# Convolution products of four channel groups moved among the state steps of a state-space layer

## The chip, the cores and the metric

The kernel runs on one core of one Trainium2 chip. The metric is the device time of one execution in microseconds (us), as the median of several runs. TensorE is called PE below and its weight loader PEld; DVE is VectorE, ACT is ScalarE, POOL is GpSimd, and SP is the queue that issues most of the DMAs. TensorE's clock has two levels here, 1.2 and 2.4 GHz; the profile gives the granted clock as a share of the upper one, so 0.50 is 1.2 GHz.

## The reference, cut to what matters

The model is a state-space layer beside a mixture of experts, then an attention beside another mixture of experts. The change touches the state-space layer alone. Its input x has 8 sequences of 1024 tokens with 256 channels, and each channel d has a state h of 16 numbers:

```
h = einsum('dnm,bdm->bdn', A, h) + Bm * x_t
y_t = einsum('dn,bdn->bd', Cm, h) + Dm * x_t
```

Everything after it (a normalization, a GELU, an output matrix, two expert layers) uses y as it comes.

## The kernel before, in words

The sequence is cut into 8 blocks of 128 tokens (TB = 8, P = 128), so that there are NT = 64 blocks over the 8 sequences. The 256 channels form NG = 32 groups of CG = 8. Inside a block the recurrence is a convolution: y is a lower-triangular Toeplitz matrix of 128 x 128 per channel times the block's inputs. Across blocks, the state at the start of a block is carried on by a chain of steps.

**State steps** (L1142 to L1148). Block state c+1 comes from block state c, one after the other, for c = 1 to 6. A step is 64 products, 32 groups in two halves of 64 rows, with weights of 64 x 64 (`vb`) and a moving operand of 64 x 8 (`hs`), all into bank 5. Each float32 product is two PE instructions, so a step has 128. VectorE then adds the block's own part (L1714) and so makes `hs` for the next step: PE waits on the semaphore `states`, VectorE on `step_ps`.

**Outputs** (`out_pair`, L1150 to L1164). For each group, one product of 128 x 512 spreads the block states over the tokens (L1157, from `vst` and `hb`, opening the accumulation in bank 6 or 7), and eight products, one for each channel of the group, add the convolution (L1161, weights `th`, 128 x 128, moving operand 64 columns of `xn`). `hb` is made by VectorE (`spread`, L1723), `vst` is copied by ScalarE (`copy_v`, L841), and ScalarE stores the bank when the group is done (`store_y`, L846). Two `hb`, two `vst` and two banks are used in turn: `hb` and `vst` of group g wait for the semaphore `y_ps` to count group g-2, and the bank waits for `y_done`.

**Toeplitz tiles** (L433 to L440). `th` has TR = 4 buffers of 512 KB. SP loads groups 0 to 3 into them as soon as the kernels stand in DRAM (L435), and then, in a loop, group g+4 into the buffer of group g when `y_ps` has counted group g. `th_in0` to `th_in3` count the landings. After the loop SP waits for `y_ps` to count all 32 groups (L442) and for `rows_stored` (L443), and then loads the first rows of the experts (L446).

**GpSimd's queue** (L584 to L595). At the same time GpSimd issues 128 indirect DMAs that bring token rows to their experts, and 8 for padding, in an order with due times written by hand: DMA number 53 + 6m waits for the count m + 1 of `step_ps` (L582). When all have landed it raises `rows_stored`.

The banks 0 to 3 are idle from the state steps to the end of the outputs. The code that waits and works in one step:

```
for c in range(1, TB - 1):
    pe.wait_ge(sem("states"), c + 1)
    for g in range(NG):
        for r in halves:
            last = nc.tensor.matmul(bank[5][r, ...], vb[r, g, P:], hs[r, g, :, c], ...,
                                    tile_position=(r.start, r.start))
    last.then_inc(sem("step_ps"), 1)
```

Each matmul with a `tile_position` of this kind uses a quarter of the array (tiles of 64 x 64); the products of the outputs use all of it (128 x 128).

Of the kernel before, what the change touches and what calls it, by code (L numbers as in the profile page):

```python
# [34 lines left out]
def bass_ssm_moe_then_attention_moe(  # L35
# [5 lines left out]
    ALU, ACT, AX = mybir.AluOpType, mybir.ActivationFunctionType, mybir.AxisListType  # L41
    ds = bass.ds
# [4 lines left out]
    NT = NB * TB  # L47
    N = NB * S
    ST = A_in.shape[1]
    CG = P // ST  # L50
    NG = D // CG
    DK = D // P
    E, _, I = wg_in.shape
    H = w1_in.shape[2]
    HK = H // P
# [7 lines left out]
    TR = 4  # L63
# [18 lines left out]
    with ctx:  # L82
        def sb(name, shape, dt=f32, c=ctx):
            return c.enter_context(nc.sbuf_tensor(name, shape, dt))

        def pb(name, shape, dt=f32, c=ctx):
            return c.enter_context(nc.psum_tensor(name, shape, dt))
# [5 lines left out]
        def sem(name):  # L93
            if name not in sems:
                sems[name] = ctx.enter_context(nc.semaphore(name))
            return sems[name]
# [47 lines left out]
        yb = sb("yb", [P, NT, D])  # L144
# [10 lines left out]
        xn = sb("xn", [P, NT, ROW], f32, cX)  # L155
# [42 lines left out]
        th = sb("th", [P, TR, CG, P], f32, cS)  # L198
        vst = sb("vst", [P, 2, P], f32, cS)
        hb = sb("hb", [P, 2, CG, NT], f32, cS)  # L200
# [96 lines left out]
        bank = [pb(f"bank{i}", [P, 512]) for i in range(8)]  # L297

        def view(i, pat, **k):
            return bank[i][:, :].rearrange(pat, **k)  # L300
# [83 lines left out]
        def _(sp):  # L384
# [4 lines left out]
            with nc.allow_non_contiguous_dma(reason="small"):  # L389
# [43 lines left out]
                toep = bass.AP(kpad.tensor, 0, [[CG * 2 * P, NG], [1, P], [2 * P, CG], [1, P]])  # L433
                for r in range(TR):
                    sp.dma_start(th[:, r, :, :], toep[r]).then_inc(sem(f"th_in{r}"), 16)  # L435
                with sp.Fori(1, NG // TR) as t:
                    for r in range(TR):

                        sp.wait_ge(sem("y_ps"), t * TR + (r - TR + 1))
                        sp.dma_start(th[:, r, :, :], toep[ds(t * TR + r, 1)].rearrange("o s l i -> s (o l) i")).then_inc(sem(f"th_in{r}"), 16)  # L440
# [310 lines left out]
        def _(act):  # L751
# [84 lines left out]
            def copy_v(g, r):  # L836

                if not isinstance(g, int) or g >= 2:
                    act.wait_ge(sem("y_ps"), g - 1)
                    act.sem_inc(sem("act_passed"), 1)  # L840
                nc.scalar.activation(vst[:, r:r + 1, :], vv[:, ds(g, 1), 0:P], ACT.Copy).then_inc(sem("vst"), 1)  # L841

            def store_y(g, r):
                act.wait_ge(sem("y_ps"), g + 1)
                act.sem_inc(sem("act_passed"), 1)
                nc.scalar.activation(yb[:, :, ds(g * CG, CG)], view(6 + r, "p (l i) -> p i l", l=CG), ACT.Copy).then_inc(sem("y_done"), 1)  # L846

            for r in range(2):
                copy_v(r, r)
            with act.Fori(0, NG // 2 - 1) as t:  # L850
                for r in range(2):
                    copy_v(t * 2 + (r + 2), r)
                    store_y(t * 2 + r, r)
            for r in range(2):
                store_y(NG - 2 + r, r)
# [160 lines left out]
        def _(pe):  # L1016
# [113 lines left out]
            for c in range(NG // GC):  # L1130
                if c >= 4:
                    pe.wait_ge(sem("gt"), c - 3)
                for g in range(GC * c, GC * c + GC):
                    for q in range(P // QT):
                        o = (g - GC * c) * 2 * NT
                        last = nc.tensor.matmul(bank[3 + c % 4][q * QT:(q + 1) * QT, o:o + 2 * NT].rearrange("p (t o) -> p t o", o=2),
                                                pt[:, g, q * QT:(q + 1) * QT], xn[:, :, g * CG + 2 * q:g * CG + 2 * q + 2],
                                                start=True, stop=True, tile_position=(0, q * QT), skip_group_check=True)
                last.then_inc(sem("g_ps"), 1)

            pe.wait_ge(sem("gt"), NG // GC)
            for c in range(1, TB - 1):  # L1142
                pe.wait_ge(sem("states"), c + 1)
                for g in range(NG):
                    for r in halves:
                        last = nc.tensor.matmul(bank[5][r, g * NB:(g + 1) * NB], vb[r, g, P:], hs[r, g, :, c], start=True, stop=True,
                                                tile_position=(r.start, r.start), skip_group_check=True)
                last.then_inc(sem("step_ps"), 1)  # L1148

            def out_pair(u, h2):  # L1150
                t = u * 2 + h2
                for r in range(2):
                    pe.wait_ge(sem("vst"), t * 2 + (r + 1))
                    pe.wait_ge(sem("hb"), t * 2 + (r + 1))
                    if not isinstance(t, int) or t:
                        pe.wait_ge(sem("y_done"), t * 2 + (r - 1))
                    nc.tensor.matmul(bank[6 + r][:, :], vst[:, r, :], hb[:, r, :, :].rearrange("p l i -> p (l i)"),  # L1157
                                     start=True, stop=False, skip_group_check=True)
                    pe.wait_ge(sem(f"th_in{2 * h2 + r}"), u * 16 + 16)
                    for l in range(CG):  # L1160
                        last = nc.tensor.matmul(bank[6 + r][:, l * NT:(l + 1) * NT], th[:, 2 * h2 + r, l, :],  # L1161
                                                xn[:, :, ds(t * 2 * CG + (r * CG + l), 1)].rearrange("p i o -> p (i o)"),
                                                start=False, stop=(l == CG - 1), skip_group_check=True)
                    last.then_inc(sem("y_ps"), 1)  # L1164

            for h2 in range(2):
                out_pair(0, h2)
            with pe.Fori(1, NG // TR) as u:
                for h2 in range(2):
                    out_pair(u, h2)  # L1170
# [11 lines left out]
            for kd in range(DK):  # L1182
                for m in range(DK):
                    last = nc.tensor.matmul(bank[7][:, kd * D:(kd + 1) * D], raws[1][:, m, kd * P:(kd + 1) * P], waT[:, m, :],
                                            start=(m == 0 and kd == 0), stop=(m == DK - 1), skip_group_check=True)
# [890 lines left out]
```

## Time and profile before

| what | value |
|---|---|
| median of 3 runs | 1564.04 us (1560.18 to 1567.31) |
| the profiled execution's own time | 1567.04 us |
| its span, first to last instruction | 1565.4 us |
| around the span | 1.64 us |
| mean granted clock of TensorE | 0.954 |
| busy share of the span | PE 92%, PEld 79%, DVE 68%, POOL 54%, ACT 41% |

A busy share is an average over stages that have different limits. What a change is worth is read from the stage where it stands, here the stretch from about 166 to 306 us: the state steps, then the outputs. Idle time of an engine that is not the bottleneck costs nothing.

### The profile page before, as it was taken

Reading aid. Unit: us, or ns where it says so; the run is one execution under the profiler, and the core shown is the slowest. Engines: PE = TensorE matmul, PEld = TensorE weight load, DVE = VectorE, ACT = ScalarE, POOL = GpSimd, SP = SyncE. Lnnn points to the kernel's source line nnn. Section 1 sums busy time; section 2 is a strip of 40 time slices with the busy share of each in tenths; the row PEclk is TensorE's granted clock in tenths of the full one; section 3 lists DMA queues with packets and bytes.
Section 4 is the critical chain, followed back from the end, with each engine's and each line's share of the span. In section 5 each row is a group of like instructions: output and inputs, shape, how many; then the busy total and the mean of one; then the engine's idle time right before and its main releaser. Section 6 shows DMA issues by size and latency. Waiting matters only on the chain.

```text
span 1565.4 us, 34406 instructions
## 1 busy us (share of the span) xinstructions
PE 1447.3 (92%) x11142; PEld 1235.1 (79%) x11144; DVE 1061.7 (68%) x2605; ACT 634.9 (41%) x1442; POOL 849.8 (54%) x789
## 2 busy tenths in 40 slices
PE   6788899999999989998639999999999999999996
PEld 6677888777777766666428899889988989988995
DVE  5665112257777667888777777869786786977763
ACT  4855113346666557776423222322322332232231
POOL 2117776446666633777744645555564555646432
PEclk8999669999999999999869999999999999999998
DMA  6623759965555544667386534353442434345310
GB/s 189 232 88 107 215 155 279 239 196 166 194 183 177 182 160 152 229 210 225 134 236 153 114 72 112 72 102 78 103 97 63 90 81 116 81 98 116 69 47 36
DMA packets 233761, 220.95 MB, mean 141 GB/s; under 512 B 111564, under 2 KB 191572, under 8 KB 233640
## 3 DMA queue, kind: packets, MB, share of 16 engines
q1 hardware_dynamic: 188360, 118.63, 30.1%
q0 software_dynamic: 41168, 100.43, 19.9%
q8 instruction: 78, 1.28, 0.4%
q10 hardware_dynamic: 4112, 0.26, 0.2%
q14 instruction: 43, 0.35, 0.1%
HBM read 133.14 MB, written 87.84 MB: 141 GB/s over the span
## 4 chain that ended last, share of the span: by engine, by line
PE 51%; DVE 8%; issue 2%; ACT 1%; DMA 0%; POOL 0%; DVEq 0%; SPq 0%; ACTq 0%; POOLq 0%
PE bank L1419 23%; PE bank L1406 23%; DVE xn L1847 2%; PE bank L1312 1%; PE bank L1307 1%; DVE yb L1858 1%; DVE est L1818 1%; PE bank L1295 1%; DVE yb L1873 1%; PE bank L1321 1%; PE bank L1360 1%; DMA yl<-expert_rows 0%; PE bank L1286 0%; DVE oh L1888 0%; DVE qa L1885 0%
## 5 line engine op out<-in xcount | busy, mean ns | idle before, releaser
L994 ACT ACTIVATE hf<-bank,b1c 128x512 f32<-128x512 f32 x256 | 176.3, 689 | 448.6 <-PE bank L1406 356.2
L1419 PE MATMUL bank<-w2h,hTl 128*128 128x256 f32 x1024 | 290.4, 284 | 0.0
L1419 PE MATMUL bank<-w2l,hTh 128*128 128x256 f32 x1024 | 290.3, 284 | 0.0
L1419 PE MATMUL bank<-w2h,hTh 128*128 128x256 f32 x1024 | 290.3, 284 | 0.0
L2008 DVE TENSOR_TENSOR hTl<-hf,hTh 128x512 fp32r<-128x512 f32 x256 | 238.8, 933 | 8.8
L706 POOL DMA_INDIRECT out_dram<-fp,idxu x128 | 132.3, 1034 | 187.5 <-DVEq L2024 156.1
L698 POOL DMA_INDIRECT fp<-out_dram,idxu x128 | 144.0, 1125 | 161.6 <-issue 99.8
L1406 PE MATMUL bank<-fTh,w1h 128*128 128x512 f32 x512 | 206.3, 403 | 27.0 <-DVE fTl L1999 24.8
L1406 PE MATMUL bank<-fTl,w1h 128*128 128x512 f32 x512 | 203.7, 398 | 0.0
L608 POOL DMA_INDIRECT expert_rows<-ey,eidx x136 | 143.7, 1057 | 109.3 <-DVE ey L1774 72.3
L1406 PE MATMUL bank<-fTh,w1l 128*128 128x512 f32 x512 | 202.6, 396 | 0.0
L1419 PEld LDWEIGHTS bank<-w2l,hTh 128*128 128x128 f32 x1024 | 196.9, 192 | 1.4
L1419 PEld LDWEIGHTS bank<-w2h,hTh 128*128 128x128 f32 x1024 | 196.9, 192 | 1.4
L1419 PEld LDWEIGHTS bank<-w2h,hTl 128*128 128x128 f32 x1024 | 196.9, 192 | 0.0
L2007 DVE CAST hTh<-hf 128x512 fp32r<-128x512 f32 x256 | 135.4, 529 | 62.9 <-ACT hf L994 56.4
L588 POOL DMA_INDIRECT dispatched<-xn,slot_u x128 | 126.9, 991 | 68.5 <-issue 43.7
L643 POOL DMA_INDIRECT dispatched<-xn,slot x128 | 126.0, 985 | 57.8 <-issue 35.3
L1221 PE MATMUL bank<-wgu,eT 128*128 x544 | 142.1, 384 | 0.3 <-issue 0.2
L1406 PEld LDWEIGHTS bank<-fTh,w1h 128*128 128x128 f32 x512 | 97.5, 190 | 49.4 <-issue 25.1
L1406 PEld LDWEIGHTS bank<-fTl,w1h 128*128 128x128 f32 x512 | 97.2, 190 | 24.8
L1221 PEld LDWEIGHTS bank<-wgu,eT 128*128 128x128 f32 x544 | 102.5, 191 | 17.8 <-issue 4.4
L1406 PEld LDWEIGHTS bank<-fTh,w1l 128*128 128x128 f32 x512 | 97.4, 190 | 21.6
(299 smaller groups left out, 2604.9 us busy)
## 6 DMA issues: line engine op xcount, KB each, us to landing
er<-dispatched SPq DMA_DIRECT2D x34, 518.0 KB
th<-conv_kernels SPq DMA_DIRECT2D x32, 512.0 KB, 5.8
yl<-expert_rows SPq DMA_DIRECT2D x16, 1024.0 KB, 7.7
fq<-dispatched SPq DMA_DIRECT2D x128, 128.0 KB, 3.8
turned_rows<-xt SPq DMA_DIRECT2D x32, 256.0 KB, 2.4
xr<-in_L_attn_x_dram SPq DMA_DIRECT2D x16, 512.0 KB, 4.0
out_dram<-yb SPq DMA_DIRECT2D x8, 1024.0 KB, 7.0
wr<-in_L_ffn_w_dram POOLq DMA_DIRECT2D x14, 512.0 KB, 6.8
```

The lines of the kernel that those rows point to most:

```text
L588: nc.gpsimd.indirect_dma_start(disp, bass.IndirectOffsetOnAxis(ap=slot_u[:, i, k:k + 1], axis=0), xn[:, i, :], None).then_inc(sem("dispatc ...
L608: nc.gpsimd.indirect_dma_start(yexp, bass.IndirectOffsetOnAxis(ap=eidx[:, r, a, :], axis=0), ey[:, r, a, :], None).then_inc(sem(f"e_out{r} ...
L643: nc.gpsimd.indirect_dma_start(disp, bass.IndirectOffsetOnAxis(ap=slot1[:, i, k:k + 1], axis=0), xn[:, i, :], None).then_inc(sem(f"seconds ...
L698: nc.gpsimd.indirect_dma_start(fp[:, par, j, :], None, o_rows, bass.IndirectOffsetOnAxis(ap=idxu[:, par, j, :], axis=0), bounds_check=N - ...
L706: nc.gpsimd.indirect_dma_start(o_rows, bass.IndirectOffsetOnAxis(ap=idxu[:, par, j, :], axis=0), fp[:, par, j, :], None, bounds_check=N - ...
L994: nc.scalar.activation(hf[:, j % 2, :], bank[2 + j % 2][:, :], ACT.Relu, bias=b1c[:, ds(e, 1), j]).then_inc(sem("hf"), 1)
L1221: last = nc.tensor.matmul(bank[2 + r][:, 0:2 * I], eT[:, r, k, :], w.rearrange("p o i -> p (o i)"), start=(k == 0), stop=(k == DK - 1))
L1406: last = nc.tensor.matmul(o[:, :], wt[r][:, k, w:w + P], xx[:, k, :], start=first, stop=(k == DK - 1 and xx is fTl))
L1419: last = nc.tensor.matmul(o, x, y[r][:, j, :], start=(j == 0 and i == 0 and a % 2 == 0), stop=(j == HK - 1 and i == 2), skip_group_check=True)
L1847: y.mark(v.scalar_tensor_tensor(out=row, in0=yl[:, r, a, k, :], scalar=gates[:, n * 4 + a, k:k + 1], in1=row, op0=ALU.mult, op1=ALU.add))
L2007: u.run(v.tensor_copy(hTh[:, j, :], hf[:, j % 2, :]))
L2008: v.tensor_tensor(hTl[:, j, :], hf[:, j % 2, :], hTh[:, j, :], ALU.subtract).then_inc(sem("h_lo"), 1)
```

## The change

The 32 convolution products of groups 0 to 3 leave the outputs and are issued by PE among the state steps 2 to 6 (`early_products`): one after each of the groups 7, 15 and 23 of a step, and up to four after the step's last product. They open the accumulation in the banks 0 to 3, one bank for a group. When the last product of a buffer of `th` is issued, `th_early` counts it, and SP loads the tiles of groups 4 to 7 into the four buffers on that count. In the outputs the groups 0 to 3 are left with the product of 128 x 512 alone (`out_early`), which closes the accumulation, and ScalarE stores them from banks 0 to 3. Groups 4 to 31 are as before.

```diff
@@ sync
-                with sp.Fori(1, NG // TR) as t:
+                for r in range(TR):
+                    sp.wait_ge(sem("th_early"), r + 1)
+                    sp.dma_start(th[:, r, :, :], toep[TR + r]).then_inc(sem(f"th_in{r}"), 16)
+                with sp.Fori(2, NG // TR) as t:
@@ scalar
-            def store_y(g, r):
+            def store_y(g, r, b=6):
...
-                nc.scalar.activation(yb[:, :, ds(g * CG, CG)], view(6 + r, ...
+                nc.scalar.activation(yb[:, :, ds(g * CG, CG)], view(b + r, ...
...
-            with act.Fori(0, NG // 2 - 1) as t:
+            for t in range(TR // 2):
+                for r in range(2):
+                    copy_v(t * 2 + (r + 2), r)
+                    store_y(t * 2 + r, r, 2 * t)
+            with act.Fori(TR // 2, NG // 2 - 1) as t:
@@ tensor
+            early = [(r, l) for r in range(TR) for l in range(CG)]
+            def early_products(k):
+                for r, l in early[:k]:
+                    if l == 0:
+                        pe.wait_ge(sem(f"th_in{r}"), 16)
+                    ins = nc.tensor.matmul(bank[r][:, l * NT:(l + 1) * NT], th[:, r, l, :],
+                                           xn[:, :, r * CG + l:r * CG + l + 1].rearrange("p i o -> p (i o)"),
+                                           start=(l == 0), stop=False, skip_group_check=True)
+                    if l == CG - 1:
+                        ins.then_inc(sem("th_early"), 1)
+                del early[:k]
             for c in range(1, TB - 1):
                 pe.wait_ge(sem("states"), c + 1)
                 for g in range(NG):
                     for r in halves:
                         last = nc.tensor.matmul(bank[5][r, g * NB:(g + 1) * NB], ...
+                    if c > 1 and g in (7, 15, 23):
+                        early_products(1)
                 last.then_inc(sem("step_ps"), 1)
+                if c > 1:
+                    early_products(4)
+            early_products(len(early))
+            def out_early(g):
+                r = g % 2
+                pe.wait_ge(sem("vst"), g + 1)
+                pe.wait_ge(sem("hb"), g + 1)
+                nc.tensor.matmul(bank[g][:, :], vst[:, r, :], hb[:, r, :, :].rearrange("p l i -> p (l i)"),
+                                 start=False, stop=True, skip_group_check=True).then_inc(sem("y_ps"), 1)
...
-            for h2 in range(2):
-                out_pair(0, h2)
+            for g in range(TR):
+                out_early(g)
```

## Rows read from the trace of the kernel before

**Rows 1.** The page: TensorE's granted clock in 40 equal slices, in tenths.

```profile
PEclk8999669999999999999869999999999999999998
```

**Rows 2.** Windows by stage: length, busy us (instructions) by engine, clock, DMA share, GB/s.

```profile
172.97:211.52 38.55, 34.98 (x640) 34.51 (x640) 3.08 (x5) 0.00 (x0) 29.11 (x32) 0.50 0.40 135
...
212.40:226.00 13.60, 13.60 (x46) 10.50 (x47) 1.80 (x3) 1.59 (x4) 10.32 (x11) 0.50 0.49 154
...
229.70:305.38 75.68, 75.41 (x505) 61.58 (x504) 18.70 (x27) 22.06 (x55) 45.67 (x45) 1.00 0.99 259
```

**Rows 3.** Windows of line 1146 (state steps): length, PE, PEld, clock, DMA share, GB/s.

```profile
166.45:168.00 1.55, 1.55 (x54) 1.55 (x55) 1.00 1.18 261
172.97:179.97 7.00, 7.00 (x128) 6.90 (x128) 0.50 0.81 261
```

**Rows 4.** Timeline, a state step: start, us, engine, operation, count, idle before, releaser.

```profile
180.69 6.90 PEld L1146 LDWEIGHTS bank<-hs,vb 64*64 64x64 f32 x128 [0.81 <-DVE hs L1714]
```

**Rows 5.** Timeline of the outputs, PE: groups 0, 1 and 4.

```profile
212.36 2.05 PE L1157 MATMUL bank<-hb,vst 128*128 128x512 f32 x2 [1.53 <-DVE hb L1723]
214.20 3.52 PE L1161 MATMUL bank<-xn,th 128*128 128x64 f32 x16
217.52 2.01 PE L1157 MATMUL bank<-hb,vst 128*128 128x512 f32 x2
...
227.89 1.99 PE L1161 MATMUL bank<-xn,th 128*128 128x64 f32 x16
229.70 1.04 PE L1157 MATMUL bank<-hb,vst 128*128 128x512 f32 x2
230.58 1.65 PE L1161 MATMUL bank<-xn,th 128*128 x13
```

**Rows 6.** Timeline of the outputs, DVE and ACT: what a finished group releases.

```profile
230.04 0.69 DVE L1723 TENSOR_TENSOR hb<-hs,mask 128x512 f32<-128x512 f32 x1 [2.00 <-PE bank L1161]
...
230.09 0.31 ACT L841 ACTIVATE vst<-vv 128x128 f32 x1 [1.89 <-PE bank L1161]
...
230.30 0.58 ACT L846 ACTIVATE yb<-bank 128x512 f32 x1
```

**Rows 7.** Timeline and windows where TensorE changes its tile, at 1.2 GHz.

```profile
35.42 1.97 PE L1027 MATMUL bank<-ident,xn 128*128 128x128 f32 x8
...
36.76 0.64 PE L1027 MATMUL bank<-ident,xn 128*128 128x128 f32 x2
...
35.42 1.57 PEld L1027 LDWEIGHTS bank<-ident,xn 128*128 128x128 f32 x8 [0.38 <-issue]
37.32 1.12 PEld L1069 LDWEIGHTS bank<-ub,vb 64*64 64x64 f32 x20 [0.33 <-issue]
...
34.40:37.30 2.90, 2.89 (x24) 2.21 (x24) 2.87 (x14) 1.99 (x5) 0.00 (x0) 0.50 0.54 179
```

**Rows 8.** Windows and timeline of two places where the clock rises.

```profile
55.60:58.80 3.20, 2.98 (x24) 2.19 (x24) 0.76 (x3) 2.75 (x9) 0.00 (x0) 0.50 0.56 204
58.90:62.00 3.10, 2.54 (x56) 2.21 (x58) 3.06 (x10) 2.96 (x7) 0.00 (x0) 1.00 0.65 207
...
817.73 0.77 PE L1406 MATMUL bank<-fTh,w1h 128*128 128x512 f32 x1 [24.76 <-DVE fTl L1999]
...
823.41 0.40 PE L1406 MATMUL bank<-fTh,w1l 128*128 128x512 f32 x1
```

**Rows 9.** Timeline, GpSimd's DMA number 83; then the waits of SP's queue, 140 to 312 us.

```profile
219.01 0.96 POOL L588 DMA_INDIRECT dispatched<-xn,slot_u  x1 [0.30 <-issue]
...
SPq L446 <- PE bank L1161: 5.9, 1, 5.9
SPq L443 <- POOLq L595: 4.6, 1, 4.6
```

**Rows 10.** Line 435, the first four Toeplitz tiles: starts and landing.

```profile
L435 SPq DMA_DIRECT2D th<-conv_kernels x4: 2338/2480/5547, 158.5 to 168.9; - x4
...
DMA to landing us min/median/max: 10.7/11.0/13.5
```

More of the change, by code:

```diff
@@ L841, in copy_v @@
                 nc.scalar.activation(vst[:, r:r + 1, :], vv[:, ds(g, 1), 0:P], ACT.Copy).then_inc(sem("vst"), 1)
-            def store_y(g, r):
+            def store_y(g, r, b=6):
                 act.wait_ge(sem("y_ps"), g + 1)
                 act.sem_inc(sem("act_passed"), 1)
-                nc.scalar.activation(yb[:, :, ds(g * CG, CG)], view(6 + r, "p (l i) -> p i l", l=CG), ACT.Copy).then_inc(sem("y_done"), 1)
+                nc.scalar.activation(yb[:, :, ds(g * CG, CG)], view(b + r, "p (l i) -> p i l", l=CG), ACT.Copy).then_inc(sem("y_done"), 1)
             for r in range(2):
                 copy_v(r, r)
-            with act.Fori(0, NG // 2 - 1) as t:
+            for t in range(TR // 2):
[3 more added lines that the diff above has]
+            with act.Fori(TR // 2, NG // 2 - 1) as t:
                 for r in range(2):
```

## The prediction, made before the changed kernel was run

> **What bounds the kernel now.** I read the page first. The granted clock falls to 0.6 in two neighbouring slices of 39 us, the fifth and sixth, as nowhere else [rows 1]; that is where the change stands. The windows by stage then say what PE does there. From 172.97 to 211.52 us run the state steps 2 to 6, 640 PE instructions in 38.55 us, at a granted clock of 0.50, which is 1.2 GHz. The outputs begin at 212.36; their first 13.6 us are at 0.50 too, and from 229.70 to the end, 75.68 us, it is 1.00 [rows 2]. PE is busy all through the outputs, so they are bound by PE, and SP's first load of the experts waits for their last group: 5.9 us after the other condition, GpSimd's rows, was met [rows 9]. Time lost or won on PE here moves everything behind it, up to a gain of 5.9 us; then GpSimd's rows would end last.
>
> A state step is a chain. Its 128 instructions take 7.00 us [rows 3], then the weight loader is idle for 0.81 us while VectorE adds [rows 4]. The change means to fill that gap. The clock was 1.00 when step 1 began, and 54 instructions ran in 1.55 us; in step 2, at 0.50, 128 need 7.00 us, so 28.7 ns each became 54.7 ns [rows 3]. What went before the fall was a wait for VectorE and then these products of 8 columns.
>
> **The price of a product.** At 1.2 GHz, eight products of L1161 fill the time from 214.20 to 217.52, 0.415 us each. At 2.4 GHz, 227.89 to 229.70, they take 0.226 us each [rows 5]. The steps run at 1.2 GHz, so 0.415 counts.
>
> **The price of a change of tile.** The steps use tiles of 64 x 64, the products 128 x 128, so every insertion switches twice. No row of the steps shows a switch; the nearest are in the stage of turns, at a clock of 0.50: between L1041 and L1027 the loader idles 0.38 us, and between L1027 and L1069 0.33 us, while the eight loads of L1027 follow each other without a gap [rows 7]. Part of the 0.33 us is the last matmul still streaming. Eight matmuls make 1.97 us and the last two 0.64, so they stand 0.22 us apart; the last began at 36.76 + 0.22 = 36.98, and the next tile's load came 0.34 us later instead of 0.22. A switch then costs 0.12 us, an insertion 0.24. The bounds are nothing (if a product's load hid behind the step's) and 0.35 a switch, the mean of the idles. I take 0.12, which leaves out what the engine does in any case.
>
> The Trainium skill, "TensorEngine Tiling (Array Packing)", section "Key Properties", says that a change of the tiling mode, not of the tile alone, drains the engine. By that rule the switches speak against this change; the trace agrees, with those idles of 0.33 and 0.38 us. With no drain the steps would grow by 9.6 us and by the rule with 0.12 a switch by 14.2, both worked out next from rows.
>
> **What the steps gain.** Steps 2 to 6 take 15 products inside: 15 x (0.415 + 0.24) = 9.8 us, all on the chain, since the products of the step itself wait behind them. Behind the steps 2 to 5 stand four more: 4 x 0.415 + 0.24 = 1.90 us, of which the gap hides 0.81; 1.09 us stick out, times 4 is 4.4 us. Behind step 6 one is left (32 - 15 - 16 = 1); it lies in the wait of 1.53 us for `hb` [rows 5] and costs nothing. Sum: **+14.2 us**. Without switches it is 15 x 0.415 + 4 x (1.66 - 0.81) = 9.6; at 0.35 a switch, 15 x 1.115 + 4 x 1.55 = 22.9.
>
> **What the outputs lose.** Groups 0 to 3 take 212.36 to 229.70 now, 17.34 us, most of it at 1.2 GHz. After the change four products of 128 x 512 remain. One takes 214.20 - 212.36 = 1.84 us at 1.2 GHz and 230.58 - 229.70 = 0.88 at 2.4 [rows 5]. They come one behind another, a denser stream than now. Where such streams began at 1.2 GHz, the clock rose within 3.2 us (from 55.60) and 5.7 us (from 817.73) [rows 8]; I take the middle, 4.5. That is 2.4 products of four; the other 1.6 come at about 1.0 us each, because each waits for its `hb`, 0.69 us of VectorE and two hand-offs [rows 6]. Group 4 then waits until ScalarE has copied `vst` and stored group 2, 0.31 + 0.58 us and hand-offs behind the release [rows 6], against 0.88 of the product that runs meanwhile: 0.4 us at most. Sum 6.4 us, with bounds of 5.5 (rise after 3.2 us) and 7.8 (no rise: 4 x 1.84 + 0.4). Saved: 17.34 - 6.4 = **10.9 us**.
>
> **The other queues.** SP's first four loads are issued by 168.9 and land 13.5 us later at most, 182.4 [rows 10]; the first tile is needed in step 2, about 175, and it was issued at 158.5; the fourth not before step 5. No wait. The second four loads stand in SP's queue ahead of its loop only, and each is issued earlier than now: nothing. GpSimd's DMA 83 waits for step 6. That ends now at about 210.9, and the DMA starts at 219.01 [rows 9]; with 14.2 us on the steps it would start at 225.1, 6 us late. `rows_stored` then moves from 5.9 us ahead of the last group to 5.9 + 3.3 - 6.1 = 3.1 us ahead: hidden still, but half of that cover is gone. ScalarE's four unrolled stores do the same work as the loop's.
>
> **Sum.** +14.2 - 10.9 = +3.3 us against the profiled execution's 1567.04 (span 1565.4): 1570.3, rounded to **1570 us**. The profiled execution stands 3.0 us over the median, and its outputs stayed at 1.2 GHz for 13.6 us. Where the clock rises a group or two earlier, the kernel before is 2.4 us a group faster (5.16 against 2.69 us, [rows 5]); the changed one hardly depends on it. So I set the absolute time, and the loss against the median may be 6 us, 0.4%. A measurement of this kernel can tell about 0.5%, 7.8 us, from no change. The forecast is inside it. Its own range is 1565 to 1575.
>
> **Rivals.**
> - *Clock stays up in the steps.* The seven whole-array products in each step might keep TensorE at 2.4 GHz. A step would be 128 x 28.7 ns = 3.7 us instead of 7.00 [rows 3], the products 0.226 us; even with all switches the steps would be some 10 us shorter than now and the outputs 12 us. But GpSimd's rows land when they do, so only 5.9 us arrive [rows 9]: 1561 us. The Trainium skill, "TensorE: Matmul & The Clock Gate", section "What's actually happening", says that the throttled state is the default and activity releases it, which speaks for this rival. Against it: the fall comes in step 1, which gets no product, and while group 1 ran eight whole-array products in a row at 0.50 the clock did not rise [rows 2, 5]. Chance 0.08.
> - *Switches are free.* Loads are pulled ahead and the chain takes 9.6 us: 9.6 - 10.9 = -1.3, 1566 us, or 1564 with an early rise. The rows of the switch speak against it. Chance 0.15.
> - *Slower: the clock does not rise in the four products.* They have waits for `hb` between them. They would take 7.8 us, and the groups from 4 on would run at 5.16 instead of 2.69 us until 13.6 us have passed in all, or for 13.6 us anew: 1.1 to 2.6 groups x 2.47 = 2.8 to 6.5 us. 14.2 - 9.5 + 2.8 to 6.5 = +7.5 to +11.2, about 1576 us. For it: three such products, each with its group, did not raise the clock before 226 [rows 2]. Against it: they stood alone between products of 64 columns, and the streams of [rows 8] did raise it. It decides if the clock is 0.50 still when group 4 begins. Chance 0.17.
>
> The forecast keeps 0.60. The range, 8 in 10, reaches to the edge of the third rival and of the first: 1562 to 1577. Faster by over 0.5% (under 1556) needs more than the 5.9 us that GpSimd leaves: 0.03. Slower by over 0.5% (over 1571.9) is most of the third rival and a quarter of the forecast's own range: 0.31. Within: 0.66.
>
> **What would show it.** In the profile after: a clock of 0.50 from step 1 to the outputs; loads idle at each switch inside a step; steps 2 to 5 some 10.7 us apart instead of 7.7; groups 0 to 3 of the outputs in 6 to 7 us with the clock rising among them; GpSimd's DMA 83 waiting for step 6; SP's load of the experts still waiting for PE. Wrong would be: steps at 1.00, steps apart by less than 9.5 us, or outputs of groups 4 to 6 over 5 us each.

## The result, and the profile after

The changed kernel takes 1566.61 us (median of 20 runs, 1559.88 to 1573.62), the kernel before beside it 1562.64 us (20 runs, 1558.08 to 1567.31). The ratio is 1.0030, with an interval of 1.0019 to 1.0041 (the quotient of the two medians is 1.0025): slower, by 4.0 us between the medians, and inside the 0.5% that was set as the bound. The profiled execution took 1569.44 us, 2.40 more than the profiled one of before.

The page of the kernel after: its span, and the granted clock in 40 slices.

```profile
span 1567.8 us, 34379 instructions
...
PEclk8999659999999999999959999999999999999998
```

The low stretch is where it was [rows 1]. The windows by stage show its edges (length, then busy us and instructions of PE, PEld, DVE, ACT and POOL, clock, DMA share, GB/s):

```profile
173.35:226.51 53.16, 53.16 (x703) 50.43 (x703) 2.56 (x4) 0.00 (x0) 34.28 (x36) 0.50 0.42 138
...
171.19:232.60 61.41, 59.77 (x740) 53.96 (x736) 6.45 (x10) 1.50 (x4) 40.45 (x43) 0.50 0.45 146
232.70:300.00 67.30, 67.07 (x440) 54.13 (x440) 18.00 (x26) 20.78 (x52) 47.65 (x47) 1.00 0.95 264
```

The first line runs from the start of step 2 to VectorE's add behind step 6: 53.16 us at 0.50, with PE busy all the time. In the kernel before the same stretch, 172.97 to 210.87, was 37.90 us long. The clock is 0.50 from step 1 to 232.60, among the first outputs, then 1.00 to the end of the stage.

The timeline of PE (start, us, line, operation, count, idle before, releaser), with the second step, the third and the first outputs:

```profile
173.35 1.88 PE L1167 MATMUL bank<-hs,vb 64*64 64x8 f32 x32 [0.71 <-DVE hs L1747]
175.16 0.69 PE L1156 MATMUL bank<-xn,th 128*128 128x64 f32 x2
175.78 1.88 PE L1167 MATMUL bank<-hs,vb 64*64 64x8 f32 x32
...
182.44 1.97 PE L1156 MATMUL bank<-xn,th 128*128 128x64 f32 x8
184.34 1.88 PE L1167 MATMUL bank<-hs,vb 64*64 64x8 f32 x32
...
228.01 5.96 PE L1180 MATMUL bank<-hb,vst 128*128 128x512 f32 x8 [0.93 <-DVE hb L1756]
234.21 1.12 PE L1190 MATMUL bank<-hb,vst 128*128 128x512 f32 x2 [0.23 <-ACT yb L849]
...
236.98 1.04 PE L1190 MATMUL bank<-hb,vst 128*128 128x512 f32 x2
```

L1156 holds the early products, L1180 the four outputs that are left of groups 0 to 3. Inside a step one product follows each of its first three quarters, as at 175.16. The four behind the step take 184.34 - 182.44 = 1.90 us. Groups 0 to 3 of the outputs then take 234.21 - 228.01 = 6.20 us, and group 4 another 2.77.

VectorE's adds behind the steps, in its timeline:

```profile
167.05 0.40 DVE L1744 COPY hs<-ub 128x256 f32<-128x256 f32 x1
172.68 0.61 DVE L1747 TENSOR_TENSOR hs<-bank,ub 128x256 f32<-128x256 f32 x1 [5.24 <-PE bank L1167]
182.56 0.64 DVE L1747 TENSOR_TENSOR hs<-bank,ub 128x256 f32<-128x256 f32 x1 [9.27 <-PE bank L1167]
193.55 0.64 DVE L1747 TENSOR_TENSOR hs<-bank,ub 128x256 f32<-128x256 f32 x1 [10.35 <-PE bank L1167]
...
226.51 0.63 DVE L1747 TENSOR_TENSOR hs<-bank,ub 128x256 f32<-128x256 f32 x1 [10.36 <-PE bank L1167]
```

The same engine in the kernel before, with the copy that makes the first `hs` and the adds behind step 1 and step 6:

```profile
165.88 0.41 DVE L1711 COPY hs<-ub 128x256 f32<-128x256 f32 x1
172.30 0.62 DVE L1714 TENSOR_TENSOR hs<-bank,ub 128x256 f32<-128x256 f32 x1 [6.01 <-PE bank L1146]
...
210.87 0.62 DVE L1714 TENSOR_TENSOR hs<-bank,ub 128x256 f32<-128x256 f32 x1 [7.10 <-PE bank L1146]
```

A step took 7.71 us before (6.90 + 0.81, [rows 4]). Step 2 has three products inside and takes 9.88, so one of them costs (9.88 - 7.71) / 3 = 0.72 us, of which 0.415 is the product. Every later step, 10.99 us, also bears what sticks out of the four behind the step before it: 10.99 - 9.88 = 1.11 us. The weight loader of the kernel after shows where part of that price lies:

```profile
175.16 0.51 PEld L1156 LDWEIGHTS bank<-xn,th 128*128 128x128 f32 x2
175.78 1.79 PEld L1167 LDWEIGHTS bank<-hs,vb 64*64 64x64 f32 x32
```

The loads of the product end at 175.16 + 0.51 = 175.67, and those of the step go on 0.11 us later.

SP's last wait for PE between 140 and 316 us (engine, line, waited for, total us, times, longest), and GpSimd's DMA number 83 in its timeline:

```profile
SPq L449 <- PE bank L1194: 2.9, 1, 2.9
```

```profile
226.76 0.96 POOL L591 DMA_INDIRECT dispatched<-xn,slot_u  x1 [3.71 <-PE bank L1167]
```

PE still ends last, but only 2.9 us behind GpSimd's rows, where it was 5.9 [rows 9]: the DMA that waits for step 6 starts at 226.76 instead of 219.01 and moves everything behind it in its queue.

### The profile page after: what moved, and what is told of

It is laid out like the page before. It is cut to its first block, busy times and chain, and to the rows that moved or that the text cites. A ratio compares the mean times of both kernels' runs of the same rounds, so it can differ in the third digit from the quotient of the medians.

```text
span 1567.8 us, 34379 instructions
## 1 busy us (share of the span) xinstructions
PE 1451.1 (93%) x11142; PEld 1235.4 (79%) x11144; DVE 1063.2 (68%) x2605; ACT 635.8 (41%) x1442; POOL 853.9 (54%) x789
## 4 chain that ended last, share of the span: by engine, by line
PE 51%; DVE 8%; issue 3%; ACT 1%; DMA 0%; POOL 0%; DVEq 0%; SPq 0%; ACTq 0%; POOLq 0%
PE bank L1452 23%; PE bank L1439 23%; DVE xn L1880 1%; PE bank L1340 1%; PE bank L1345 1%; PE bank L1328 1%; DVE yb L1891 1%; DVE est L1851 1%; DVE yb L1906 1%; PE bank L1354 1%; PE bank L1393 1%; DMA yl<-expert_rows 0%; PE bank L1319 0%; PE bank L1367 0%; DVE oh L1921 0%
```

## The experiments

Each was timed beside the kernel before on the same chip. "Stage" is the time from VectorE's copy that makes the first `hs` to SP's load of the experts, each in one profile; the copy itself came at 163.0 to 170.9 us in the profiles, and that difference is left out. The step is the distance of VectorE's adds, the four groups the time of groups 0 to 3 in the outputs.

| kernel | ratio (interval) | median us, runs | step us | four groups us | stage us |
|---|---|---|---|---|---|
| before | 1 | 1562.64, 20 | 7.71 | 17.34 | 139.8 |
| after | 1.0030 (1.0019 to 1.0041) | 1566.61, 20 | 10.99 | 6.20 | 142.7 |
| behind_only | 0.9996 (0.9983 to 1.0009) | 1559.91, 12 | 10.11 | 5.7 | 137.5 |
| three_inside | 1.0020 (1.0001 to 1.0039) | 1562.92, 12 | 10.40 | 6.1 | 139.6 |
| steps_only | 1.0092 (1.0067 to 1.0118) | 1574.55, 6 | 10.99 | 14.8 | 150.5 |
| dense_first | 0.9991 (0.9974 to 1.0009) | 1559.21, 12 | 7.71 | 13.24 | 135.5 |
| warm | 1.0178 (1.0157 to 1.0199) | 1588.30, 5 | 13.15 | 14.25 | 164.6 |
| warm_light | 1.0099 (1.0078 to 1.0119) | 1576.09, 6 | 11.04 | 11.56 | 151.4 |
| gap8_dense | 0.9947 (0.9931 to 0.9964) | 1553.27, 6 | 7.72 | 10.69 | 131.6 |
| gap8_only | 0.9976 (0.9955 to 0.9996) | 1557.37, 12 | 7.72 | 11.33 | 134.2 |
| dense_again | 0.9995 (0.9975 to 1.0014) | 1560.32, 12 | 7.72 | 13.06 | 136.7 |
| gap8_again | 0.9965 (0.9944 to 0.9987) | 1556.64, 12 | 7.72 | 10.65 | 132.9 |

The medians of before were 1560.96 (29 runs) beside the kernels from behind_only to dense_first, 1561.61 (11) from warm to gap8_dense, and 1561.57 (29) beside the last three.

**behind_only: no insertion inside a step.** All seven products of a step stand behind it.

```diff
-                    if c > 1 and g in (7, 15, 23):
-                        early_products(1)
                 last.then_inc(sem("step_ps"), 1)
                 if c > 1:
-                    early_products(4)
+                    early_products(7)
```

> The changed kernel with no product inside a step and up to seven behind it. My theory: each insertion into a step costs the chain 0.415 us a product and 0.3 us for two changes of tile, so the steps 2 to 5 come 10.99 - 3 x 0.72 + 3 x 0.415 = 10.1 us apart, and step 6 is 2.2 us shorter with 0.3 us more behind it: 4 x 0.9 + 1.9 = 5.5 us less than the changed kernel, about 1561 us, a ratio to the kernel before of 0.999. Rival, that only the number of products counts and not the switches: the place changes nothing but what the gap hides, already full, so steps stay 11.0 us apart and the time 1566 us.

**three_inside: the same three products, in one place.**

```diff
-                    if c > 1 and g in (7, 15, 23):
-                        early_products(1)
+                    if c > 1 and g == 15:
+                        early_products(3)
```

> The changed kernel with the three products of a step in one insertion behind group 15 instead of three insertions. The products are the same, the changes of tile within the steps are 10 instead of 30. My theory: an insertion of three takes 3 x 0.415 + 0.3 = 1.55 us instead of 2.16, steps 10.4 us apart, 5 x 0.61 = 3.0 us less than the changed kernel, about 1563.5 us. Rival, no price of a switch: the same 11.0 us apart and 1566.6 us.

Both kept the 32 products in the steps and took only insertions away. PE's timeline of behind_only:

```profile
174.50 7.00 PE L1167 MATMUL bank<-hs,vb 64*64 64x8 f32 x128 [0.71 <-DVE hs L1745]
181.43 3.25 PE L1156 MATMUL bank<-xn,th 128*128 128x64 f32 x14
184.61 7.00 PE L1167 MATMUL bank<-hs,vb 64*64 64x8 f32 x128
```

and of three_inside:

```profile
176.94 1.54 PE L1156 MATMUL bank<-xn,th 128*128 128x64 f32 x6
178.41 3.59 PE L1167 MATMUL bank<-hs,vb 64*64 64x8 f32 x64
181.93 1.97 PE L1156 MATMUL bank<-xn,th 128*128 128x64 f32 x8
183.82 3.59 PE L1167 MATMUL bank<-hs,vb 64*64 64x8 f32 x64
```

With two insertions fewer, a step fell from 10.99 to 10.40 us; with three fewer, to 10.11. That is (10.99 - 10.40) / 2 = 0.295 and (10.99 - 10.11) / 3 = 0.293 us for an insertion, two changes of tile: the same price from two kernels, and the 0.72 - 0.415 = 0.30 of the kernel after. An insertion is not free. Whether its 0.3 us is the change of tile or the break in the stream of small loads, no run separates, as none inserts products of the step's own tile. behind_only also shows what a gap holds: seven products take 184.61 - 181.43 = 3.18 us and lengthen the step by 10.11 - 7.71 = 2.40, so 0.78 us are hidden, about one product and its switches. Against after, behind_only's ratio is lower by 0.0034, which is 5.3 us of 1561, as expected. That of three_inside is lower by 0.0010, but the two intervals overlap: its price is read from the steps and not from the time.

**steps_only: the products in the steps, the outputs as before.** The kernel before with the 32 products added among the steps, into the idle banks, where nothing reads them; the outputs do all of their own work.

```diff
+            early = [(r, l) for r in range(TR) for l in range(CG)]
+            def early_products(k):
...
+                    if c > 1 and g in (7, 15, 23):
+                        early_products(1)
                 last.then_inc(sem("step_ps"), 1)
+                if c > 1:
+                    early_products(4)
+            early_products(len(early))
```

> The kernel before with the 32 products added among the state steps as the change has them, into the idle banks, where nobody reads them; the outputs do all their work as before. It shows the price of the first half of the change alone. My theory: steps 11.0 us apart as in the changed kernel, the outputs' first four groups 15 to 17 us as before, so 15 us over the kernel before: about 1578 us, ratio 1.0095. Rival, that part of the loss in the steps is hidden by GpSimd's rows or made good later: under 1572 us.

The steps' part alone costs 0.92%, 14.4 us of 1561, where the trace of after had the steps grow by 15.3. The outputs in the same run were not those of [rows 5]. In PE's timeline:

```profile
227.29 2.04 PE L1174 MATMUL bank<-hb,vst 128*128 128x512 f32 x2 [0.93 <-DVE hb L1740]
229.13 3.51 PE L1178 MATMUL bank<-xn,th 128*128 128x64 f32 x16
232.45 2.01 PE L1174 MATMUL bank<-hb,vst 128*128 128x512 f32 x2
234.24 2.66 PE L1178 MATMUL bank<-xn,th 128*128 128x64 f32 x16
236.72 1.04 PE L1174 MATMUL bank<-hb,vst 128*128 128x512 f32 x2
...
242.11 1.04 PE L1174 MATMUL bank<-hb,vst 128*128 128x512 f32 x2
```

The same code in the same order took 14.8 us for the four groups instead of 17.34, because the clock rose in the second group (8.4 us after the outputs began), not in the third (13.7 us). What the outputs save is then 14.8 - 6.2 = 8.6 to 17.34 - 6.2 = 11.1 us, by where the clock rises; between the ratios of steps_only and after it is 0.0062, 9.7 us.

**dense_first: the dense opening of the outputs without the early products.** The kernel before, with the four products of 128 x 512 one behind another into banks 0 to 3, and then the 32 convolution products. VectorE makes the first `hb` and ScalarE the first `vst` on a count of their own (`dense`) for it.

```diff
-            for h2 in range(2):
-                out_pair(0, h2)
+            for g in range(TR):
+                pe.wait_ge(sem("vst"), g + 1)
+                pe.wait_ge(sem("hb"), g + 1)
+                nc.tensor.matmul(bank[g][:, :], vst[:, g % 2, :], ..., start=True, stop=False, ...).then_inc(sem("dense"), 1)
+            for g in range(TR):
+                pe.wait_ge(sem(f"th_in{g}"), 16)
+                for l in range(CG):
+                    last = nc.tensor.matmul(bank[g][:, l * NT:(l + 1) * NT], th[:, g, l, :], ...)
+                last.then_inc(sem("y_ps"), 1)
```

> The kernel before with no product among the steps; in the outputs the four products of 128 x 512 of groups 0 to 3 come first, one behind another, into the idle banks, and then their 32 products of the convolution. My theory: the dense stream raises the clock within 6 us, as in the changed kernel, and the 32 products then cost 0.226 us each: 6.0 + 7.2 = 13.3 us for the four groups instead of 15 to 17.3, steps untouched at 7.7 us: 2 to 4 us under the kernel before, about 1560 us, ratio 0.998. Rival, that the clock rises as late as before: 4 x 1.84 + 32 x 0.415 = 20.6 us at 1.2 GHz, no gain or a loss of up to 3 us, 1563 to 1566 us.

The four groups took 13.24 us, as expected, and the stage of its profile is 4.3 us shorter than that of before. In the times the gain is not clear of noise: the ratio is 0.9991, and its interval, 0.9974 to 1.0009, holds both no difference and the 0.998 expected. dense_again is the same kernel a second time, with 0.9995 and the same reach (0.9975 to 1.0014):

> The kernel with the dense stream alone once more, beside the other two. My theory: the four groups in 13.3 us against 15 to 17 of the kernel before, ratio 0.998 to 0.999.

PE's timeline of dense_again shows one place where some of the gain went:

```profile
227.46 1.04 PE L1162 MATMUL bank<-hb,vst 128*128 128x512 f32 x2
229.03 2.09 PE L1166 MATMUL bank<-xn,th 128*128 x16 [0.54 <-DMA th<-conv_kernels]
230.94 1.04 PE L1162 MATMUL bank<-hb,vst 128*128 128x512 f32 x2
232.38 2.08 PE L1166 MATMUL bank<-xn,th 128*128 x16 [0.40 <-DMA th<-conv_kernels]
234.29 1.04 PE L1162 MATMUL bank<-hb,vst 128*128 128x512 f32 x2
236.97 1.04 PE L1162 MATMUL bank<-hb,vst 128*128 128x512 f32 x2
```

Groups 4 and 5 start 3.48 and 3.35 us before the next, where 2.68 follows: their tiles land late. With all four large products in front the first buffer of `th` comes free later: SP's first load of L440 starts 9.4 us after the last add, at 222.34, where it was 7.1 us in the kernel before, at 217.92. That gives back 1.5 us of what the dense order won here, and 0.4 us in the profile of dense_first. The rest can be that the kernel before does better than the 17.34 us of its profile in many runs, as in the profile of steps_only; this was not measured run by run.

**warm and warm_light: can the clock be held up?** The kernel before, with added products of 128 x 512 (`keep_busy`) into bank 7, which nothing reads at that time: one ahead of step 1, one behind each step, and inside each step two (warm) or one (warm_light).

```diff
+            def keep_busy():
+                nc.tensor.matmul(view(7, "p (t d) -> p t d", t=2), ident[:, :], xn[:, 0:2, 0:D], start=True, stop=True)
+            keep_busy()
             for c in range(1, TB - 1):
...
+                    if g in (10, 21):
+                        keep_busy()
                 last.then_inc(sem("step_ps"), 1)
+                keep_busy()
```

> The kernel before with three whole-array products of 128 x 512 added to each state step (two inside, one behind) and one ahead of step 1, into an idle bank that nobody reads. It is the rival of the clock in its pure form. If such products keep TensorE at 2.4 GHz, a step takes 3.7 us for its own work, 2 x 1.05 for the two inside and about 1.05 behind, 6.9 us apart instead of 7.7 in spite of the added work, and the outputs run at 2.4 GHz from the start, 10.8 us for the first four groups. PE would be ready 9 us earlier, but GpSimd's rows end last then: about 4 us under the kernel before, 1557 us, with SP's load of the experts released by GpSimd. My theory says that this ceiling holds. If the clock falls all the same, a product of 128 x 512 costs 1.7 us and more, and steps come 12 us apart: about 1585 us.

> As the kernel with three added products of 128 x 512 a step, with two: one inside, one behind. If the clock stays up: steps 5.8 us apart, outputs at 2.4 GHz, and the same ceiling by GpSimd's rows, about 1557 us. If it falls: steps 10.2 us apart, about 1573 us.

PE's timeline and the windows of warm:

```profile
169.00 1.13 PE L1143 MATMUL bank<-xn,ident 128*128 128x512 f32 x2
170.05 1.39 PE L1150 MATMUL bank<-hs,vb 64*64 64x8 f32 x40
171.37 2.07 PE L1143 MATMUL bank<-xn,ident 128*128 128x512 f32 x2
```

```profile
166.00:171.10 5.10, 5.10 (x106) 3.54 (x105) 0.00 (x0) 0.00 (x0) 3.88 (x5) 1.00 1.13 323
171.20:246.20 75.00, 75.00 (x703) 48.89 (x699) 5.73 (x9) 0.79 (x2) 40.49 (x43) 0.50 0.25 84
246.40:252.00 5.60, 5.60 (x40) 4.64 (x40) 1.39 (x2) 1.59 (x4) 4.14 (x5) 1.00 0.86 257
```

The clock fell all the same, and stayed at 0.50 for 75 us in which PE had no idle time; the added products took 2.07 us instead of 1.13. With one inside a step it fell too (11.04 us for a step, where 10.2 was expected). One insertion more made 13.15 - 11.04 = 2.11 us; less the 1.84 of such a product [rows 5], that leaves 0.27 us for the two changes of tile, near the price above. The rival of a clock that stays up is not borne out by any of the kernels that put products into the steps. What would hold it there, if anything does, stays open.

**gap8_dense: only what a gap holds, and the dense opening.** Group 0's eight products alone go into the steps: one behind each of the steps 2 to 5, the last four behind step 6, none inside. Groups 1 to 3 follow the dense opening.

```diff
+            early = [(r, l) for r in range(1) for l in range(CG)]
...
                 last.then_inc(sem("step_ps"), 1)
+                if c > 1:
+                    early_products(1)
+            early_products(len(early))
...
+            for g in range(TR):
...
+                                 start=(g > 0), stop=(g == 0), skip_group_check=True).then_inc(sem("dense" if g else "y_ps"), 1)
+            for g in range(1, TR):
...
```

> No product inside a step and only as many as the waits hide: group 0's eight, one behind each of steps 2 to 5 (0.72 us in a gap of 0.81) and four behind step 6; in the outputs the four products of 128 x 512 first, then the other 24. My theory: steps 7.7 us apart as in the kernel before, the four groups 6.0 + 24 x 0.226 = 11.4 us: 1.5 us under the kernel that has the dense stream alone, about 1558 us, ratio 0.998. Rival, that even one product in the gap delays the step: steps 8.2 us apart or more, no gain.

> The kernel with both parts once more. The sum of the parts, 3 us and 1.5 to 3 us, is 4.5 to 6 us: a ratio of 0.996 to 0.997. The measured 0.9947 was 8 us; if it stays there, the parts work on each other: the four groups then take under 11 us, and what is over lies ahead of the steps or behind the outputs.

**gap8_only: the gaps alone.** The same eight products in the gaps; the outputs go in the old order, the first group with its large product alone.

```diff
+            early = [(r, l) for r in range(1) for l in range(CG)]
...
-            for h2 in range(2):
-                out_pair(0, h2)
+            pe.wait_ge(sem("vst"), 1)
+            pe.wait_ge(sem("hb"), 1)
+            nc.tensor.matmul(bank[0][:, :], vst[:, 0, :], ..., start=False, stop=True, ...).then_inc(sem("y_ps"), 1)
+            out_pair(0, 0, 1)
+            out_pair(0, 1)
```

> One part of the best kernel so far alone: group 0's eight products in the gaps (one behind each of steps 2 to 5, four behind step 6), the outputs otherwise in the order of the kernel before. My theory, that what the gaps hide is free: steps 7.7 us apart, eight products of 0.415 us gone from the outputs, 3 us under the kernel before, ratio 0.998. Rival, that the dense stream does it all: no difference to the kernel before within 0.1%.

PE's timeline of gap8_again, and SP's waits in it:

```profile
171.51 7.00 PE L1163 MATMUL bank<-hs,vb 64*64 64x8 f32 x128 [0.71 <-DVE hs L1744]
178.44 0.69 PE L1154 MATMUL bank<-xn,th 128*128 128x64 f32 x2
179.24 7.00 PE L1163 MATMUL bank<-hs,vb 64*64 64x8 f32 x128
...
211.11 5.33 PE L1189 MATMUL bank<-hb,vst 128*128 128x512 f32 x8
216.28 5.66 PE L1194 MATMUL bank<-xn,th 128*128 128x64 f32 x48
221.76 1.04 PE L1177 MATMUL bank<-hb,vst 128*128 128x512 f32 x2
224.46 1.04 PE L1177 MATMUL bank<-hb,vst 128*128 128x512 f32 x2
```

```profile
SPq L443 <- POOLq L595: 8.3, 1, 8.3
...
SPq L446 <- PE bank L1181: 1.7, 1, 1.7
```

The steps stay 7.72 us apart: a product and its two switches are hidden whole in VectorE's time. The four groups take 10.65 us, and no tile is late: group 0's buffer is reloaded as soon as its large product is done, at 213.33, 3.9 us after the last add, where dense_again needed 9.4. gap8_dense beats both kernels, with 0.9947 of before, and 0.9965 in gap8_again; that is 8.3 and 4.9 us. The two parts, measured beside gap8_again, gave 0.9976 and 0.9995, which together are about its ratio. The first part is more than the gaps: with group 0's products gone, the first two large products of gap8_only stand together, and its clock rose 4.9 us after the first of them. The intervals of gap8_dense and gap8_again overlap, so the difference between the two need not be more than noise. SP now waits for PE only 1.7 us longer than for GpSimd, so little more is to be had here from PE.

## Why the prediction came out as it did

- **The steps.** Forecast +14.2 us, measured +15.3 (37.90 to 53.16). The products behind the steps cost what was said: 1.90 us each time, and 1.11 us a step sticks out (1.09). The term that was too small is the switch, whose 0.12 us came from another stage's rows: the runs showed 0.15, and on 15 insertions that is 15 x (0.72 - 0.655) = 1.0 us. The Trainium skill, "TensorEngine Tiling (Array Packing)", section "Key Properties", says that a change of mode drains the engine; the 0.29 to 0.30 us for an insertion's two changes fit that, but don't show that it is a drain.
- **The outputs.** Forecast 6.4 us for the four products, measured 6.20; the clock rose 4.6 us after their start (4.5 was taken). In the other six profiles with four large products in front it rose 2.9 to 4.9 us after the first of them. In the order of before it was 13.7 us in the profile of before, 8.4 in steps_only, and 7.3 and 1.6 in warm and warm_light, where an added large product stood right ahead. Saved 11.1 us instead of 10.9 against that one profile, and 9.7 between the ratios; the 14.8 us of steps_only fit that. Of the 11.1 us, 4.1 came with the dense order alone (17.34 to 13.24 in dense_first); the 32 products were worth the other 7.0 us there, at the higher clock, and cost 15.3 among the steps.
- **The other queues.** No tile of groups 4 to 7 was waited for, ScalarE's store held group 4 for 0.23 us (0.4 at most was said), and the cover of GpSimd's rows shrank to 2.9 us (3.1).
- **The sum.** +15.3 - 11.1 = +4.2 us against +3.3. SP's load of the experts starts 4.05 us later in the profile; 1.17 of that lay ahead of the stage, where the copy of `hs` came at 167.05 instead of 165.88, so 2.9 us belong to the stage. What lies between 4.2 and 2.9 is luck: step 1, which the change leaves as it was, took 5.63 us from the copy to the add instead of 6.42, because the clock fell 4.1 us behind the copy and not 2.2 (at 171.2 and at 168.1), and groups 4 to 31 took 0.5 us less. So the stage came out near the forecast with steps that cost more than was said. Of the 4.05, 2.4 are left at the end of the span; where the rest comes back was not followed.
- **The time itself.** The step that failed is the one from "hardly depends" to "so I set the absolute time": the sum was set on the profiled execution's 1567.04 us. That execution lies 4.4 us over the median of 1562.64, and the changed kernel's own profiled one 2.8 us over its median, so the changed kernel's runs are not steadier. They spread over 13.7 us, where the 20 runs of before spread over 9.2 and two later sets of 29 over 12.5 and 14.5. The premise held in the outputs: their first four groups took 6.20, 5.7 and 6.1 us in the three profiles with the dense opening of the change, but 17.34 and 14.8 in the old order. The whole time depends on the clock even so. Over the 20 runs of after, whose mean granted clocks go from 0.951 to 0.960, a straight line gives 1.0 us less for each 0.001 more of clock (correlation -0.66); over 29 runs of before, at 0.954 to 0.966, it gives 1.0 us too (-0.80). In which stage a run loses its clock is not on record. Set on the median then shown, 1564.04 + 3.3 would have been 1567.3; the 1570 is 3.4 us above the 1566.61 measured. The difference between the medians, +4.0, lies under the 6 that the text had allowed.
- **The rivals.** Free switches are ruled out by behind_only and three_inside; the time that this rival gave, 1566 us, is near the one measured, but not by its way. The clock that doesn't rise is ruled out by the window from 232.70 and the 2.77 us of group 4. The clock that stays up is ruled out by the steps of after at 0.50, and warm, with far larger products, doesn't bring it about either.

Shown are the price of an insertion, that the steps' part alone loses 14 us, and that the outputs' part gives back about 10. That the clock's rise in the outputs changes the time is shown for two profiles (17.34 and 14.8 us for the same code); that it makes the spread of the runs is not shown, only that the longer runs have the lower mean clock.

## What to carry to other kernels

Work that is moved into a chain's gaps is free only up to the gap: here one product in each gap of 0.8 us cost nothing, seven cost 2.4 us a step, and each insertion inside the chain, with its two changes of tile, cost 0.3 us more. So fill the gaps to their length, and leave the rest where it was; what has to be moved all the same costs less in one place than in several. A sum made against one profiled execution forecasts the difference; the absolute time is to be set on the median of the runs.

## What the runs showed of the hardware

Two things were not expected. TensorE's clock stayed at 0.50 for 75.00 us with PE busy for 75.00 us in warm, although three products of 128 x 512 were added to each step; it was at 1.00 by 246.40, 7.4 us after the outputs began at 238.97. The Trainium skill, "TensorE: Matmul & The Clock Gate", section "What's actually happening", says that activity releases the throttle; these steps show an engine that the profile has busy throughout and whose clock was not released, and the measurement decides. And the same code of the outputs, in the kernel before and in steps_only, took 17.34 or 14.8 us for their first four groups, by where the clock rose.
